# Gated update: order and lags of VectorE's stages

### What is the reference?

```python
gi = agg @ w_ih.T + b_ih          # agg: mean of the messages of a node
gh = x @ w_hh.T + b_hh            # x: the layer-normed nodes, 3125 x 256
i_r, i_z, i_n = jnp.split(gi, 3, axis=-1)
h_r, h_z, h_n = jnp.split(gh, 3, axis=-1)
r = jax.nn.sigmoid(i_r + h_r)
z = jax.nn.sigmoid(i_z + h_z)
n = jnp.tanh(i_n + r * h_n)
x_new = (1.0 - z) * n + z * x
mu, var = mean(x_new), var(x_new)
return gamma * (x_new - mu) / jnp.sqrt(var + 1e-05) + beta   # added to x outside
```

### Which lines change?

On VectorE the list of stages gets another order and other lags: the update, until now second, comes last; moments go from lag 2 to 3, refinement from 3 to 5, finishing from 6 to 8. On ScalarE the root goes from lag 3 to 4 at the same place in the list. TensorE and GpSimd keep theirs.

```diff
@@ gated_update, VectorE @@
-                staggered(dve, [(low_part, 1), (update, 2), (moments, 2), (refine, 3), (finish, 6)])
+                staggered(dve, [(low_part, 1), (moments, 3), (refine, 5), (finish, 8), (update, 2)])
                 dve.wait_ge(S["counted"], NT)
@@ gated_update, ScalarE @@
-                staggered(act, [(prepare, 0), (copy_turned, 1), (root, 3), (gates, 2)])
+                staggered(act, [(prepare, 0), (copy_turned, 1), (root, 4), (gates, 2)])
```

### What did one profiled run look like?

One profiled execution on the slowest core, in us unless ns is written; L12 is line 12 of the kernel. 1 busy time (PEld: TensorE's weight loads), 2 busy tenths in 40 slices (PEclk: granted clock), 3 DMA queues, 4 the chain that ended last, 5 costly groups with the idle time before them and its releaser, 6 DMA issues. The chain is left out here.

```text
span 2339.8 us, 43266 instructions
## 1 busy us (share of the span) xinstructions
PE 1816.3 (78%) x10598; PEld 1403.1 (60%) x10599; DVE 1631.5 (70%) x3697; ACT 655.3 (28%) x1310; POOL 1458.6 (62%) x1483
## 2 busy tenths in 40 slices
PE   4997851988888887398866988888887988449993
PEld 2447741666666665265733866666665666439993
DVE  6829895887888886876445876767674566486774
ACT  3320000212122211143012433333333443307661
POOL 1777775777777775877766777777774110017771
PEclk8968975888888887599878999999998999569997
DMA  3002202444444445100022433443333000322235
GB/s 114 30 22 94 83 17 86 114 112 111 113 111 113 111 112 81 39 1 1 1 73 78 105 104 104 104 106 104 104 105 60 1 0 0 126 106 80 88 88 190
DMA packets 218704, 186.72 MB, mean 80 GB/s; under 512 B 152958, under 2 KB 182913, under 8 KB 218374
## 3 DMA queue, kind: packets, MB, share of 16 engines
q0 software_dynamic: 58624, 126.32, 19.6%
q1 hardware_dynamic: 156864, 56.33, 9.6%
q10 hardware_dynamic: 3142, 3.20, 0.4%
HBM read 160.00 MB, written 25.70 MB: 79 GB/s over the span
## 5 line engine op out<-in xcount | busy, mean ns | idle before, releaser
L177 POOL DMA_INDIRECT tab_rec_src<-p_pair,p_place x392 | 428.7, 1094 | 137.8 <-issue 114.8
L1718 POOL DMA_INDIRECT p_rows<-tab_msg_rows,p_rec x416 | 400.8, 963 | 138.6 <-issue 126.2
L966 POOL DMA_INDIRECT p_rows<-tab_gat_rows,p_rec x416 | 396.4, 953 | 145.0 <-issue 126.5
L1145 PE MATMUL banks<-p_msg,p_hot 128*128 128x264 f32 x832 | 301.0, 505 | 8.4 <-DVE large L1031 8.4
L1890 PE MATMUL banks<-large,p_hot_t 128*128 x832 | 210.5, 397 | 82.3 <-DVE p_msg L1773 80.8
L1890 PEld LDWEIGHTS banks<-large,p_hot_t 128*128 128x128 f32 x832 | 153.8, 193 | 136.3 <-issue 118.1
L1145 PEld LDWEIGHTS banks<-p_msg,p_hot 128*128 128x128 f32 x832 | 178.7, 244 | 94.4 <-DVE large L1031 60.2
L1773 DVE TENSOR_TENSOR p_msg<-banks,p_rows 128x512 f32<-128x512 f32 x208 | 142.0, 688 | 126.2 <-DMA p_rows<-tab_msg_rows,p_rec 113.0
L1900 PE MATMUL banks<-p_msg,p_hot 128*128 128x257 f32 x832 | 199.6, 382 | 3.6 <-ACT p_msg L1841 3.6
L1031 DVE TENSOR_TENSOR large<-large,banks 128x264 f32 x416 | 177.7, 427 | 29.3 <-DVE large L1031 1.7
L1784 DVE TENSOR_TENSOR large<-large,banks 128x257 f32 x416 | 174.1, 418 | 30.0 <-issue 13.5
(11 more groups left out here) (513 smaller groups left out, 3916.2 us busy)
## 6 DMA issues: line engine op xcount, KB each, us to landing
p_low<-tab_low_rows SPq DMA_DIRECT2D x14, 896.0 KB
p_rec<-tab_rec_gat SPq DMA_DIRECT2D x416, 9.0 KB
p_rows<-tab_gat_rows,p_rec POOLq DMA_INDIRECT x416
p_rec<-tab_rec_src SPq DMA_DIRECT2D x416, 1.0 KB
p_rows<-tab_msg_rows,p_rec POOLq DMA_INDIRECT x416
tab_rec_src<-p_pair,p_place POOLq DMA_INDIRECT x392
p_w_l<-in_e_w SPq DMA_DIRECT2D x8, 512.0 KB, 7.9
p_w<-in_e_w SPq DMA_DIRECT2D x8, 512.0 KB
```

Of the source, the lines that this page charges most:

```text
L177: nc.gpsimd.indirect_dma_start(table[0:EP, :], bass.IndirectOffsetOnAxis(ap=place[:, s, j:j + 1], axis=0), pair[:, s, j, :], None).then_in ...
L966: nc.gpsimd.indirect_dma_start(rows[:, s, :], None, t["gat_rows"][:, :], bass.IndirectOffsetOnAxis(ap=rec[:, s, 0:1], axis=0)).then_inc(ro ...
L1145: nc.tensor.matmul(k.ps[:, PRODUCTS + n, 0:W], hot[:, c * BATCH + n, :], msg[:, c, n, :], start=True, stop=True).then_inc(multiplied, 1)
L1718: nc.gpsimd.indirect_dma_start(rows[:, s, :], None, t["msg_rows"][:, :], bass.IndirectOffsetOnAxis(ap=rec[:, s, 0:1], axis=0)).then_inc(ro ...
```

### What were the times without the change?

| | us |
|---|---|
| median of 3 runs | 2341.34 (2339.12 to 2343.95) |
| profiled execution, its own time | 2341.49 |
| span of its profile | 2339.8 |
| PE busy in the span | 1816.3 (78%) |
| DVE busy | 1631.5 (70%) |
| ACT busy | 655.3 (28%) |
| POOL busy | 1458.6 (62%) |

### What was predicted before the run?

TensorE bounds the update's first steps, then a ring of VectorE and ScalarE; about 11.5 us removed less about 1.5 added gives 10 us less, 2331 us, 8 in 10 between 2325 and 2339.

### What happened to the run time?

Faster: a run takes 0.82% less time than it did.

| | before | after |
|---|---|---|
| median, us | 2342.64 (2339.12 to 2344.86, 4 runs) | 2323.45 (2321.03 to 2324.86, 4 runs) |
| ratio to before | | 0.9918, 95% interval 0.9901 to 0.9936 |
| span of the profile | 2339.8 | 2319.2 |
| the update: first VectorE instruction to end of the last statistics | 206.9 | 190.9 |
| span behind the update | 334.5 | 334.8 |

What follows compares the result with a forecast made beforehand.

Steps and rivals of the forecast that it cites:

- VectorE and ScalarE set the pace: In the update's full rounds, a ring of both engines sets the pace; VectorE's own work with short waits is about 28.2 us.
- The moments come a step before the root, and TensorE can run ahead: In the update, moments a whole step before the root and finishing out of the update-to-low-part stretch let TensorE run ahead.
- ScalarE's copies: In the update, low parts waiting for these copies could take part of the gain; no size given.
- Of 22.2 us of waits for gates between 1820 and 1990 us about half stay, so 11.5 are removed: VectorE's waits for gates in the update, 22.2 us between 1820 and 1990: about half stay, about 11.5 us removed.
- Each root still delays gates by about 1 us: In each round, the root with its two table loads of 1.28 us still delays one tile's gates by about 1 us.
- One more finished tile behind the last update adds 1.5 us: At the update's end, one more finished tile, three instructions like the 0.47 us one, adds about 1.5 us.
- The sum: Over the kernel: about 11.5 us removed and about 1.5 us added, 10 us less, 2331 us.
- The strongest way to a slower kernel: TensorE idles about 0.7 us per tile, its clock drops one tile in four; kernel about 2347 us; chance of slower 0.08.

### Why was the prediction right in its direction and too small?

**The main cause.** VectorE works through the update from its first instruction to its last, so the update takes VectorE's waits for gates plus everything else on VectorE (its own work, 12.1 us of waits for the tanh in every kernel, and other short waits). Only the waits for gates changed: from 32.9 to 17.9 us, which is 15.0 of the 16.0 us that the update lost. In eight profiles the rest is nearly constant. The last column is TensorE's mean granted clock from the gates of the first tile to those of the last, as a share of its upper level of 2.4 GHz:

| kernel | update, us | VectorE's waits for gates | difference | clock |
|---|---|---|---|---|
| before | 206.9 | 32.9 | 174.0 | 0.96 |
| old order, all lags longer | 205.7 | 32.0 | 173.7 | 0.96 |
| old order, a step between moments and root | 201.0 | 27.6 | 173.4 | 0.97 |
| new order, root at its old lag | 200.2 | 27.0 | 173.2 | 0.98 |
| before, no table loads | 195.0 | 21.5 | 173.5 | 0.98 |
| new order and lags, finishing behind the update | 192.3 | 19.8 | 172.5 | 1.00 |
| after | 190.9 | 17.9 | 173.0 | 0.99 |
| after, no table loads | 189.9 | 17.2 | 172.7 | 1.00 |

The gates were late for two reasons that share one stage, the moments. They stood ahead of the low part that TensorE needed, and right behind the update, so that ScalarE, which reached its root in the next step, waited 2.6 to 4.4 us for them and then loaded tables with the gates standing behind it. The list is repeated in every step, so putting the update last means that the low part comes straight behind an update and the moments come behind that low part. Moving the moments with the refinement ahead of the update, while the root keeps a whole step of distance, takes away both: from 201.0 us (old order, with that distance) to 192.3 us (the same with moments and refinement ahead of the update), and finishing ahead of it too gives 190.9. One cure alone is worth less. Among kernels that all have the longer lags, the distance alone gives 4.7 us (205.7 to 201.0), the new order without the distance 5.5 us (205.7 to 200.2), both 14.8 (205.7 to 190.9), which is 4.6 more than their sum. That is how two waits that end at the same consumer behave: with one removed, the other still holds the gates.

Most of the gain is table loads that cost next to nothing any more. With a copy in place of the square root, so that no table is loaded in the loop, the kernel before took 195.0 us in the update and the kernel after 189.9. The loads cost 11.9 us before and 1.0 us after, so 10.9 of the 16.0 us are loads that the change hid, and 5.1 us are left of the change where there are none.

**The clock of TensorE has a share that stays open.** Between the gates of the first and the last tile the granted clock fell four times in the kernel before (near 1847, 1898, 1929 and 1967 us) and once in the kernel after (near 1889 us). The first fall came behind a gap of 3.09 us in which TensorE waited for a low part; this is the row of the clock from 1848 to 1850 us (0.50, in the column behind POOL), and then three of its matmuls:

```profile
1848.00:1850.00 2.00, 2.00 (x6) 1.54 (x5) 1.70 (x4) 1.05 (x4) 0.81 (x1) 0.50 0.00 0
```

```profile
1846.26 0.50 PE L2152 MATMUL banks<-own_h,p_both_h 128*128 128x512 f32 x1 [3.09 <-DVE p_both_l L1996]
...
1849.35 0.63 PE L2152 MATMUL banks<-sent_h,p_both_h 128*128 128x512 f32 x1
...
1855.60 0.40 PE L2152 MATMUL banks<-sent_h,p_both_h 128*128 128x512 f32 x1
```

A matmul of this shape took 0.63 us there and 0.40 us in the next tile, at 1.00. From the first product of the tile (1846.26) to the next transposes (1853.62) went 7.36 us, in the next tile 5.80 (1854.13 to 1859.93), so this fall cost TensorE about 1.6 us, and the gates behind it kept VectorE waiting 2.80 us. Three falls fewer are, by an estimate from these rows, at most 4.7 of the 16.0 us. All four came behind waits of TensorE for a low part (3.09, 2.27, 1.92 and 1.97 us), so they belong to the same chain as the late low parts; but no run holds the clock fixed, and how much of the gain went through it is not shown.

**Step by step.** Two terms of the sum failed: the waits removed were put at 11.5 us and measured 15.0, and 1.5 us were added for a longer end where nothing was to be added.

- *VectorE and ScalarE set the pace, with about 28.2 us of VectorE's own time in four tiles.* Nearly right: a round went from 30.0 to 28.2 us with 0.40 us of waiting for gates left in it, so VectorE's own time is 27.8 us.
- *The moments come a step before the root, and TensorE can run ahead.* Right: ScalarE's waits for moments fell from 23.7 to 2.6 us, TensorE's for low parts from 15.4 to 4.0. But the forecast named finishing as what leaves the stretch between an update and the next low part. Finishing was worth 1.4 us (192.3 to 190.9); the moments and the refinement, which leave it too, were worth 8.7 (201.0 to 192.3). ScalarE's copies, named as what could take part of the gain, took little: VectorE's low parts waited 1.7 us for them, before 1.1.
- *Of 22.2 us of waits for gates between 1820 and 1990 us about half stay, so 11.5 are removed.* This term failed. The size was nearly right for those tiles: 9.95 us stayed (17.9 less 5.63 and 2.32 for the first two tiles), so 12.3 went. But the stretch was cut too short. A wait of 2.37 us that ended at 1990.28, for the gates of the last tile behind a root, lay just outside; it went too, as did 0.4 us at the first tile. The whole update lost 15.0 us of these waits.
- *Each root still delays gates by about 1 us.* Right as a wait and too much as a price: behind five roots VectorE waited 2.40, 0.96 and three times 0.40 us, 0.9 on average. But without the table loads the update gained only 1.0 us in all, against 11.9 us in the kernel before, so most of that waiting was not the loads' doing, and the forecast did not see how much of the old cost was loads.
- *One more finished tile behind the last update adds 1.5 us.* This term failed. Finishing moved from ahead of the last update to behind it, so the last update came earlier by as much as the tail grew. The tail from that update to the end did grow, from 15.1 us (1990.28 to 2005.3) to 16.5 (1967.95 to 1984.4), but to count the waits removed and the longer tail as well counts the moved work twice. The table above shows it: lags of 8 instead of 6 never made VectorE's own chain longer.
- *The sum.* Forecast 11.5 less 1.5, so 10 us. Measured in the update 15.0 us of waits and 1.0 us of the rest (174.0 to 173.0; VectorE's busy time went from 128.8 to 127.7), so 16.0. The medians show 19.2; the other 3 us are within their uncertainty, and no instruction of the change accounts for them. The later series of the kernel before, with a median of 2340.96 us in 15 runs, makes it 17.5.
- *The strongest way to a slower kernel, TensorE's clock falling because it idles in every tile.* It did not happen. (Its price was low as well: three tiles of 6.32 us and one of 12.6 are 31.6 us a round, not some 31.) The kernel before was the one that had falls, and the change took most of them away. The granted clock over the tiles, in the column behind POOL, before and then after:

```profile
1811.00:1985.00 174.00, 158.51 (x755) 116.82 (x753) 112.52 (x292) 74.75 (x175) 18.55 (x22) 0.96 0.00 0
```

```profile
1806.00:1958.00 152.00, 147.49 (x733) 110.23 (x730) 104.67 (x275) 73.27 (x173) 18.51 (x22) 0.99 0.00 0
```

TensorE was busy 97% of the stretch instead of 91%, with gaps of up to 1.5 us for low parts instead of 3.1, and the clock rose from 0.96 to 0.99, near its upper level of 2.4 GHz.

The Trainium skill, page "ScalarE: Activation LUTs", section "Table sets: the hidden batching unit", advises to batch activations by table set. The two runs without loads put a number on what that could bring here: 11.9 us where the loads stand between a wait and the gates, 1.0 us where the inputs of the root are ready and VectorE has other work meanwhile.

### What carries over to other kernels?

In a software pipeline over several in-order engines, count the distance between a producer's and a consumer's stage by lag and by place in the list together; lengthening both lags by the same step left that distance as it was and won nothing clear (206.9 to 205.7 us). Put the work that feeds another engine first and the work with slack ahead of the stage that waits, then estimate by one engine that spans the stage: its own chain hardly changed here (172.5 to 174.0 us in eight kernels), and the change is worth the waits that go, over the whole stage with its last tile. Work that only moves along that engine is not to be added again. Ask of a table load what waits behind it: the same loads cost 11.9 us here in one order and 1.0 us in the other.

### What did the runs show of the hardware?

A switch of ScalarE's tables costs its load and little else here: the load of 1.28 us at 1916.56 is followed by the square root at 1917.86, and two loads with the root between them put the gates at 1919.37, 2.81 us after the first began. The Trainium skill, page "ScalarE: Activation LUTs", section "What ACT_TABLE_LOAD costs", has 1283 ns for the load, as in this trace, and about 1380 ns of drain beside it; the trace has no room for that drain, and the measurement decides.
